# Three moves in a pipelined attention layer: the input row's load first in its SyncE slot, one exponential ahead of a copy, one product between two subtractions

### What does this kernel compute?

```python
qkv = (x @ w_qkv).reshape(b, n, 3, N_HEADS, D_HEAD)
q = _rotate(q, cos, sin)
k = _rotate(k, cos, sin)
scores = jnp.einsum('bhqd,bhkd->bhqk', q, k) / math.sqrt(D_HEAD)
scores = jnp.where(causal[None, None], scores, -jnp.inf)
attn = jax.nn.softmax(scores, axis=-1)
out = jnp.einsum('bhqk,bhkd->bhqd', attn, v)
attn_out = out.transpose(0, 2, 1, 3).reshape(b, n, d) @ w_o
x = _layernorm(x + attn_out, axis=-1)
xq, xs = _mx_quantize(x2)      # blocks of 32, scale = max/7.5, nearest value of the grid
wq, ws = _mx_quantize(w2)
ffn = (xq * xs) @ (wq * ws).T + bias
x = _layernorm(x + ffn, axis=-1)
```

### Which lines change?

The input row's load goes from the end of a SyncE slot to its head, with its waits and with its row number b+7 as before. On ScalarE exponential 7 goes ahead of the copy of the transposed xd. On GpSimd the cosine product of row b+5 goes ahead of the third part of row b+4.

```diff
@@ SyncE
             def slot(b):
+                n = b + 7
+                if n.here:
+                    if n.after(R):
+                        sp.wait_ge(x_turned, n.count(1, 1 - R))
+                    if n.after(X):
+                        sp.wait_ge(z1_ready, n.count(1, 1 - X))
+                    sp.dma_start(x_in[:, n.x, :, :], x_v[n.c]).then_inc(s_xin[n.r], 16)
                 n = b + 1
                 if n.here:
                     sp.wait_ge(max_ready, n.count(1, 1))
...
-                n = b + 7
-                if n.here:
-                    if n.after(R):
-                        sp.wait_ge(x_turned, n.count(1, 1 - R))
-                    if n.after(X):
-                        sp.wait_ge(z1_ready, n.count(1, 1 - X))
-                    sp.dma_start(x_in[:, n.x, :, :], x_v[n.c]).then_inc(s_xin[n.r], 16)
@@ ScalarE
+                E(b - 1, 7)
                 n = b - 3
                 if n.here:
                     act.wait_ge(xd_turned, n.count(1, 1))
                     if n.after(1):
                         act.wait_ge(f_made, n.count(1, 0))
                     nc.scalar.activation(xd_t[:, :], ps_o[:, 0:N], ACT.Copy).then_inc(xd_t_ready, 1)
-                E(b - 1, 7)
                 E(b - 1, 8, 9)
@@ GpSimd
+                n = b + 5
+                if n.here:
+                    pool.wait_ge(qk_ready, n.count(1, 1))
+                    if n.after(1):
+                        pool.wait_ge(rot_ready, n.count(1, 0))
+                    nc.gpsimd.tensor_tensor(rot1[:, :, :], qk_a[:, n.r, :, :], cos_t[:, :].unsqueeze(1).broadcast_to([128, 2, N]),
+                                            ALU.mult).then_inc(rot1_ready, 1)
                 n = b + 4
                 if n.here:
                     pool.wait_ge(rest_ready, n.count(1, 1))
                     pool.wait_ge(part2, n.count(1, 1))
                     nc.gpsimd.tensor_tensor(parts[:, n.r, 2], rest[:, :, :], parts[:, n.r, 1],
                                             ALU.subtract).then_inc(part3, 1)
-                n = b + 5
...
```

More of the change, by code:

```diff
@@ L955, in slot @@
                                             ALU.subtract).then_inc(rest_ready, 1)
[L956 to L961, removed]
                 n = b + 5
@@ L968, in slot @@
                                             ALU.mult).then_inc(rot1_ready, 1)
+                n = b + 4
+                if n.here:
+                    pool.wait_ge(rest_ready, n.count(1, 1))
+                    pool.wait_ge(part2, n.count(1, 1))
+                    nc.gpsimd.tensor_tensor(parts[:, n.r, 2], rest[:, :, :], parts[:, n.r, 1],
+                                            ALU.subtract).then_inc(part3, 1)
                 n = b - 3
```

### What did one profiled run look like?

One profiled execution on the slowest core, in us unless ns is written; L12 is line 12 of the kernel. 1 busy time (PEld: TensorE's weight loads), 2 busy tenths in 40 slices (PEclk: granted clock), 3 DMA queues, 4 the chain that ended last, 5 costly groups with the idle time before them and its releaser, 6 DMA issues.

```text
span 543.5 us, 22259 instructions
## 1 busy us (share of the span) xinstructions
PE 424.4 (78%) x8675; PEld 292.1 (54%) x8675; DVE 376.2 (69%) x1104; ACT 356.7 (66%) x777; POOL 329.8 (61%) x490
## 2 busy tenths in 40 slices
PE   2317879698888879889797979699798978888862
PEld 1114556465655656556564656466565656565541
DVE  5604647687877787858686867768585868888552
ACT  3212458487877777858685867768585867777762
POOL 8565616476766675748577756737486757522343
PEclk9997569899998998979898979989797989999995
DMA  2068463726666465563647354654637363530000
GB/s 82 15 121 134 90 120 71 130 49 111 106 110 111 82 115 96 109 110 87 119 87 122 71 112 84 115 90 103 111 80 128 63 122 69 108 84 14 24 21 19
DMA packets 49495, 48.82 MB, mean 90 GB/s; under 512 B 9840, under 2 KB 43120, under 8 KB 49392
## 3 DMA queue, kind: packets, MB, share of 16 engines
q1 hardware_dynamic: 49392, 47.41, 46.2%
HBM read 30.08 MB, written 16.78 MB: 86 GB/s over the span
## 4 chain that ended last, share of the span: by engine, by line
PE 26%; DMA 19%; SPq 15%; DVE 8%; issue 5%; ACT 4%; POOL 1%; ACTq 0%; POOLq 0%; DVEq 0%
DMA x_in<-in_L_attn_x 12%; DMA scratch<-parts 7%; PE ps_v L432 6%; SPq L317 5%; SPq L306 5%; PE ps_s L346 4%; SPq L292 4%; PE ps_a L510 3%; PE ps_o L502 3%; ACT probs_x L571 3%; DVE nmax L773 3%; PE ps_o L533 2%; PE ps_t L369 2%; PE ps_o L524 1%; PE ps_s L361 1%
## 5 line engine op out<-in xcount | busy, mean ns | idle before, releaser
L571 ACT ACTIVATE probs_x<-ps_t 128x512 f32<-128x512 f32 x256 | 149.0, 598 | 52.5 <-PE ps_t L384 50.8
L346 PE MATMUL ps_s<-qk_st 48*64 48x128 bf16 (+3 forms) x2048 | 136.5, 251 | 24.1 <-ACT probs_x L571 18.0
L369 PE MATMUL ps_t<-qk_st 50*64 50x128 bf16 (+3 forms) x2048 | 135.4, 246 | 3.9 <-issue 2.9
L346 PEld LDWEIGHTS ps_s<-qk_st 48*64 48x64 bf16 x2048 | 72.7, 112 | 77.3 <-issue 32.7
L776 DVE TENSOR_REDUCE nmax<-ps_s 128x2 f32<-128x512 f32 x128 | 83.2, 672 | 10.1 <-PE ps_s L361 10.0
L780 DVE TENSOR_REDUCE nmax<-ps_s 128x2 f32<-128x384 f32 x128 | 70.9, 554 | 24.9 <-PE ps_s L361 22.2
L361 PE MATMUL ps_s<-mask_s,ident_b 64*64 64x256 bf16 (+1 forms) x640 | 86.0, 267 | 0.0
L384 PE MATMUL ps_t<-mask_t,ident_b 64*64 64x256 bf16 (+1 forms) x640 | 83.9, 260 | 0.0
L432 PE MATMUL ps_v<-probs_x,v_st 128*32 128x256 f32 (+2 forms) x1536 | 82.4, 318 | 0.1
L960 POOL TENSOR_TENSOR parts<-rest,parts 128x512 bf16<-128x512 f32 x32 | 37.0, 1158 | 68.3 <-ACT parts L637 68.3
L369 PEld LDWEIGHTS ps_t<-qk_st 50*64 50x64 bf16 x2048 | 70.1, 110 | 7.7 <-issue 4.5
(11 more groups left out here) (91 smaller groups left out, 957.2 us busy)
## 6 DMA issues: line engine op xcount, KB each, us to landing
qk_st<-scratch SPq DMA_DIRECT2D x64, 192.0 KB
qk_st<-scratch SPq DMA_DIRECT2D x64, 128.0 KB
scratch<-parts SPq DMA_DIRECT2D x96, 64.0 KB, 2.4
scratch<-parts SPq DMA_DIRECT2D x32, 192.0 KB, 2.9
x_in<-in_L_attn_x SPq DMA_DIRECT2D x32, 128.0 KB, 6.6
qk_st<-scratch SPq DMA_DIRECT2D x64, 64.0 KB
out<-y_out SPq DMA_DIRECT2D x32, 128.0 KB, 2.6
qk_st<-nmax_t SPq DMA_DIRECT2D x128, 4.0 KB
```

Of the source, the lines that this page charges most:

```text
L346: nc.tensor.matmul(bank[64 * c:64 * c + 64, col:col + w], q_st[rows, n.w, 4 * c + a, KB * b:KB * b + KB], k_st[rows, n.w, 4 * c + a, 0:w], ...
L369: nc.tensor.matmul(bank[64 * c:64 * c + 64, col:col + w], k_st[rows, n.w, 4 * c + a, KB * b:KB * b + KB], q_st[rows, n.w, 4 * c + a, KB * ...
L571: nc.scalar.activation(probs_of(n, k), ps_t[k % len(ps_t)][:, :], ACT.Exp, scale=1.0 / math.sqrt(DH)).then_inc(probs_ready, 1)
```

### How long did it take before?

| | |
|---|---|
| median of 3 runs | 545.44 us (541.01 to 548.12) |
| the profiled execution, its own time | 545.29 us |
| its span | 543.5 us |
| PE matmul busy | 424.4 us, 78% |
| DVE busy | 376.2 us, 69% |
| ACT busy | 356.7 us, 66% |
| POOL busy | 329.8 us, 61% |
| mean granted TensorE clock | 0.908 |
| chain that ended last | PE 26%, DMA 19%, SyncE's issuing 15%, DVE 8% |

### Faster or slower?

The kernel now needs 10.7% less time.

| | before | after |
|---|---|---|
| median | 544.98 us (541.01 to 548.12, 4 runs) | 492.77 us (484.47 to 501.39, 4 runs) |
| ratio | | 0.8928, interval 0.8811 to 0.9044 |
| profiled execution: its time, its span | 545.29 us, 543.5 us | 497.31 us, 495.5 us |
| mean granted TensorE clock in it | 0.908 | 0.952 |
| PE matmul busy | 424.4 us | 415.0 us |

Executions well slower than the fastest of the same kernel are left out of every ratio here, but not out of the medians, so the two differ somewhat (492.77 / 544.98 = 0.904), and the profiled execution after is one of the slower ones.

What follows compares the result with a forecast made beforehand. PE together with the input row's load was taken to set the row step. 57 + 31 x 12.9 + 39 us behind the last maximum gave 496 us, called 500 for remaining stalls; range 482 to 527.

Steps and rivals of the forecast that it cites:

- The main cause: SyncE's input-row load, put first in its slot: PE's waits for x_in, 52.8 us in 17, should vanish.
- the two smaller moves: Exponential 7 on ScalarE and cosine product on GpSimd, moved into waits of 0.75 and 2.08 us: perhaps 0.3 us off a step.
- a whole row ahead: Load at the head of the SyncE slot fetches one row further ahead, so has a whole step more to land.
- The clock: TensorE's clock loss in long steps (0.90 in one of 16.36 us) should vanish with the load's wait.
- The mean step: Step between PE's row-maximum groups: from 14.4 us towards 12.6, taken as 12.9 us over 31 steps.
- the fill: Time before the first row-maximum group, entered in the sum as 57 us.
- The way to the other side: SyncE's 11.2 us cycle stretches, or exponential delays xd copy and second norm: 555 us; slower by over 2%, chance 0.02.

### Why was the prediction right, and where its sum was off?

**The main cause, as forecast: the input row's load came too late, and moving it ended the stalls.** The prediction said that PE's waits for x_in, the input row (52.8 us in 17), would vanish once its load stood at the head of a SyncE slot. They fell to 2.0 us, and with the load's move alone the kernel took 494.81 us against 543.94 (ratio 0.9134, interval 0.8911 to 0.9357), while the two smaller moves without it gave 0.9999 (0.9939 to 1.0059). The arithmetic before: the load was issued 10.9 us behind the first transfer of the slot (274.49 to 285.35 us) and landed in 6.6 us at the median, together 17.5. PE wants it about 2.3 us behind the start of the next group of row maxima, where the next step begins (276.46 against 274.20), so in a step of 12.6 us it is wanted after 14.9. A stall of some 3 us follows; a step so lengthened gives the next load its time, and so from 215 us on long and short steps took turns.

**That it had to be a whole row ahead was not needed.** The prediction gave the load a whole step more to land. With the load in the middle of its slot, for the same row as before and issued 2.9 us into it, the kernel took 486.53 us (ratio 0.905, 0.8945 to 0.9155), with 2.3 us of waits for x_in.

**The clock, as forecast in the main.** The prediction said that the clock loss of the long steps would go with the waits. Thirteen of the 31 steps before had a mean granted clock under 1.00, most of the long ones 0.80 to 0.91; after, five do. The mean rose from 0.908 to 0.952, and PE's busy time for the same matmuls fell from 424.4 to 415.0 us: 9.4 of the 48.0 us of span. The other 38.6 us are idle time. A clock that falls after PE has stood still is what the Trainium skill describes in "TensorE: Matmul & The Clock Gate", section "What's actually happening" (two levels, 1.2 and 2.4 GHz). The trace before agrees in the main: the clock was 1.00 in the steps of 12.6 us and 0.90 in the one of 16.36 us, with its wait of 2.36 us; but a step of 14.63 us with a wait of 2.13 us (ended at 130.53 us) kept 1.00.

**The mean step was a little too short in the sum, the fill too long.** Forecast were 12.9 us a step and 57 us of fill; measured 13.08 and 50.9, with 39.2 us at the end: 50.9 + 405.4 + 39.2 = 495.5 us. The 5.5 us too few in the steps and the 6.1 us too many in the fill cancelled, which was luck. The sum took the fill over unchanged, though it had stalls of the same kind; before:

```profile
38.27 0.69 PE L493 MATMUL ps_a<-cst,x_in 128*128 128x128 f32 x2 [11.78 <-DMA x_in<-in_L_attn_x]
...
48.32 0.69 PE L493 MATMUL ps_a<-cst,x_in 128*128 128x128 f32 x2 [3.69 <-DMA x_in<-in_L_attn_x]
```

Neither wait is there after; of their 15.5 us the fill became 6.1 us shorter.

**The step that failed: the two smaller moves.** Exponential 7 went ahead of a ScalarE copy (of xd, the quantised and rescaled input of the linear layer), and a cosine product ahead of a subtraction on GpSimd. They were to take 0.3 us off a step, each filling a gap. Together they took nothing off it: an undisturbed step is 12.63 us where it was 12.55. The steps without a stall show what each does, at a clock of 1.00 all of them:

| kernel | undisturbed step | DVE busy in it | ratio |
|---|---|---|---|
| before | 12.55 us | 11.09 us | 1 |
| load moved | 12.56 us | 11.10 us | 0.9134 |
| load and exponential | 12.33 us | 11.14 us | 0.872 |
| load and cosine product | 13.24 us | 11.95 us | 0.931 |
| all three | 12.63 us | 12.13 us | 0.8928 |

The exponential's move is worth 0.2 to 0.3 us a step (most undisturbed steps with it take 12.27 to 12.36 us), by itself about what was forecast for both: it needn't wait for the transpose of xd, and PE's wait for it fell from 17.9 to 6.8 us. The cosine product's move costs 0.7 us by itself, 0.3 on top of the exponential's. It did fill the gap that was seen (GpSimd's wait for the second part fell from 62.5 to 19.3 us), but GpSimd wasn't the engine that set the step. What it did set was when its next two instructions ran, and they now lie over two instructions of VectorE's quantiser, qy and qe: means of 810 and 927 ns instead of 432 and 349, against 408 instead of 754 for the third, qn. VectorE gained 17 us of busy time (376.1 to 393.2), and its maxima reached PE later: two undisturbed steps are 1.4 us longer, and 1.1 us of that is a PE wait for a maximum that isn't there with the load's move alone. The two moves undo each other in the undisturbed step, and the whole change without its GpSimd part took 479.11 us (on another chip, against 547.88 us there: 0.872, interval 0.8638 to 0.8802). Over 31 steps the 0.2 to 0.3 us of the exponential are 6 to 9 us, and its ratio lies 0.041 below that of the load's move alone, some 22 us; how much of the rest is the exponential's and how much is the chance of long steps stays open, as the interval of the load's move alone is wide.

The Trainium skill has this in "SBUF — State Buffer", section "Who interferes with whom": VectorE in a two-port mode contends with GpSimd for one port pair, which whoever issues first holds for the whole instruction while the other is blocked, and a VectorE instruction with two inputs in SBUF contends with a GpSimd instruction that reads SBUF. The timeline agrees in the main: qe, begun at 187.60 us inside a GpSimd addition that ends at 188.69, ends at 188.84, after 1.24 us instead of 0.29. It ends 0.15 us behind the addition, sooner than its own 0.29 us. That it is the port, and not another thing shared by the two engines, no run here tells apart.

**The way to the other side didn't come.** By it SyncE's own cycle would stretch to the old step; it took 10.4 us (261.96 to the end of the load's issue at 272.34) where 11.2 had been read before. Or the xd copy's later place would delay the second norm; VectorE's wait ahead of it fell from 40.4 to 17.2 us instead.

### What carries over to other kernels?

A load at the end of an in-order queue is late by all that stands before it (10.9 us here): add its place in the queue to its landing, and compare that with when the user wants it in the shortest step, not in the mean one. Steps that alternated between long and short were the sign of such a loop here.

Before filling a gap on an engine that doesn't set the step, look at what its later instructions will then run beside. Here VectorE and GpSimd lengthened each other by more than the gap was worth (0.7 us a step lost), so each such move deserves its own run.

### What was not expected of the hardware?

The same VectorE instruction took 0.29 us or 1.24 us depending on the GpSimd instruction beside it, and the lengthening goes both ways. Here qe and qn are two instructions of VectorE's quantiser. Where qe began 0.03 us ahead of a GpSimd product, it was qe that kept its 0.29 us and the product that took 1.40 us instead of 1.27; qn, begun inside that product, took 0.89 us instead of 0.41.

The steps that are still long have no late load. In the one of 16.50 us after the change PE stands still for 1.52 us for no wait that the profile shows ("issue"):

```profile
157.47 0.32 PE L369 MATMUL ps_t<-qk_st 50*64 50x256 bf16 x2 [1.52 <-issue]
```

In the stretches after it the granted clock (third figure from the end) falls to the lower of its two levels and comes back within the step:

```profile
158.00:162.00 4.00, 4.00 (x52) 2.85 (x50) 1.25 (x3) 2.96 (x6) 1.47 (x3) 0.50 0.55 134
162.00:166.00 4.00, 4.00 (x62) 2.60 (x61) 3.64 (x11) 2.35 (x6) 1.16 (x4) 0.70 0.58 112
166.00:171.00 5.00, 4.88 (x128) 3.49 (x129) 3.90 (x13) 4.44 (x11) 4.00 (x6) 1.00 0.74 106
```

That step is 3.9 us longer than the undisturbed ones. Where the clock doesn't fall, such a pause costs less: one of 1.81 us (ended at 213.32 us) lay in this step:

```profile
209.31:223.23 13.92, 11.69 (x275) 8.28 (x271) 12.05 (x34) 11.01 (x24) 9.82 (x16) 1.00 0.65 122
```

The trace after has seven such pauses of 0.8 us or more, the one before three, and the one with the load in the middle of its slot a single one, so they can make part of the difference between executions. They fall at various instructions. What they share shows in the packets of the queue that the profile calls "instruction":

```profile
q8 instruction: 70, 1.15, 1.1%
```

All 38 pauses of 0.8 us or more in the eight traces end 2.5 to 3.8 us behind the start of the last such packet; the one that ended at 157.47 us followed a packet begun at about 154.0 us. But of the 16 packets between 129 and 230 us only three were followed by a pause. It looks as if PE waits there for its next instructions, but no run varied this, and the cause stays open.
